# A projection with 128 output rows instead of 64, and small-contraction products in row groups of their own

### What does this kernel compute?

```python
xc = silu(conv(xi) + conv_b)                       # 512 channels x 512 positions
x_dbl = xc @ W_xp                                  # 16 + 2*16 columns
dt_lo, Bm, Cm = split(x_dbl, [16, 32])
delta = softplus(dt_lo @ W_dt + dt_bias)           # contraction over 16
...
h = h * exp(dt_t * A) + (dt_t * u_t) * B_t         # scan over the 512 positions
y = einsum('bdn,bn->bd', h, C_t)
```

### Which lines change?

`W_x` has its 64 columns twice, so `XP` fills 128 rows and `xp_rows` has 128. `W_t` holds each of its four 16 x 128 blocks at the partitions of another group of 32, and each `DT` product reads its own copy of the low-rank rows. `SPREAD` contracts over 32 partitions instead of 64, and its second product reads rows of the second copy. Beside that the convolution stage is split into a stage for each tap (same places in the plan), and the order of drives stands in tables (`STEP_KINDS`, `DRIVE_SPOTS`) that give the same engine, place and order as before; a drive of VectorE in SBUF is provided for, but no step has it. A DMA scratch area is set to 2048.

```diff
-        W_x = sb("W_x", [P, CT, GROUPS * GROUP])
-        W_t = sb("W_t", [GROUP + R, CT // GROUPS, P])
+        W_x = sb("W_x", [P, CT, P])
+        W_t = sb("W_t", [GROUP * (CT - 1) + R, P])
-        xp_rows = sb("xp_rows", [GROUPS * GROUP, L])
+        xp_rows = sb("xp_rows", [P, L])
...
-            for n in range(GROUPS):
-                sp.dma_start(W_t[GROUP * n:GROUP * n + R, :, :],
-                             w_dt.rearrange("r (c g d) -> r c g d", g=GROUPS, d=P)[:, :, n, :]).then_inc(xp_weights_in, 16)
+            for c in range(CT):
+                sp.dma_start(W_t[GROUP * c:GROUP * c + R, :], w_dt[:, c * P:(c + 1) * P]).then_inc(xp_weights_in, 16)
...
-                        last = pe.matmul(bank[0:GROUPS * GROUP, :], W_x[:, c, :], late_u if c == CT - 1 else XC[:, c, :],
+                        last = pe.matmul(bank[:, :], W_x[:, c, :], late_u if c == CT - 1 else XC[:, c, :],
...
-                    n = GROUP * (i % GROUPS)
-                    product(name, i, row, lambda c: W_t[n:n + R, i // GROUPS, :], lambda c: xp_rows[n:n + R, :], 1)
+                    rows = slice(GROUP * i, GROUP * i + R)
+                    product(name, i, row, lambda c: W_t[rows, :], lambda c: xp_rows[rows, :], 1)
...
-                        r = bc_row(pair) + 2 * part + j
-                        last = pe.matmul((y_du if i == 1 else decay_p)[:, j, :], eye[0:GROUPS * GROUP, r:r + 1].to_broadcast([GROUPS * GROUP, P]),
-                                         xp_rows[:, :], start=True, stop=True)
+                        r = bc_row(pair) + 2 * part + GROUPS * GROUP * j + j
+                        rows = slice(GROUP * (r // GROUP), GROUP * (r // GROUP + 1))
+                        last = pe.matmul((y_du if i == 1 else decay_p)[:, j, :], eye[rows, r:r + 1].to_broadcast([GROUP, P]),
+                                         xp_rows[rows, :], start=True, stop=True)
...
-                elif name == "XI":
-
-                    bank, done = wait_filled(dve, name, i, row)
-                    dve.wait_ge(conv_scaled, CT * row + i + 1)
-                    for j in range(1, K):
-                        if j > 1:
-                            dve.wait_ge(conv_step, (K - 2) * (CT * row + i) + j - 1)
...
+                elif name == "TAP":
+
+                    i, j = divmod(i, K - 1)
+                    j += 1
+                    if j == 1:
+                        dve.wait_ge(conv_scaled, CT * row + i + 1)
+                    else:
+                        dve.wait_ge(conv_step, tap_order.index((i, j - 1, row)) + 1)
+                    bank, done = wait_filled(dve, "XI", i, row)
```

More of the change, by code:

```diff
@@ L30 @@
 DECAY_RING = 4
-LEAD = 3
 SKIP_PAIR = 4
@@ L72 @@
     ("XSILU", 3): (None, -43.8, None, None), ("WARM", 1): (-81.9, None, None, None),
-    ("WARM", 2): (-79.7, None, None, None),
+    ("WARM", 2): (-79.7, None, None, None), ("TAP", 0): (None, None, -41.5, None),
+    ("TAP", 1): (None, None, -41.5, None), ("TAP", 2): (None, None, -41.5, None), ("TAP", 3): (None, None, -38, None),
+    ("TAP", 4): (None, None, -38, None), ("TAP", 5): (None, None, -38, None), ("TAP", 6): (None, None, -38, None),
+    ("TAP", 7): (None, None, -38, None), ("TAP", 8): (None, None, -38, None), ("TAP", 9): (None, None, -38, None),
+    ("TAP", 10): (None, None, -38, None), ("TAP", 11): (None, None, -38, None),
 }
@@ L106 @@
     ("DUP", 3): (None, 26.5, None, None), ("VAR", 0): (None, -22.8, None, None),
+    ("TAP", 0): (None, None, -16.4, None), ("TAP", 1): (None, None, -16.4, None),
+    ("TAP", 2): (None, None, -16.4, None), ("TAP", 3): (None, None, -16.4, None),
+    ("TAP", 4): (None, None, -16.4, None), ("TAP", 5): (None, None, -16.4, None),
+    ("TAP", 6): (None, None, -15.9, None), ("TAP", 7): (None, None, -15.9, None),
+    ("TAP", 8): (None, None, -15.9, None), ("TAP", 9): (None, None, -15.9, None),
+    ("TAP", 10): (None, None, -15.9, None), ("TAP", 11): (None, None, -15.9, None),
 }
@@ L138 @@
     ("DUP", 2): (None, 15, None, None), ("DUP", 3): (None, 23.6, None, None), ("VAR", 0): (None, -26, None, None),
+    ("TAP", 0): (None, None, -16.8, None), ("TAP", 1): (None, None, -16.8, None),
+    ("TAP", 2): (None, None, -16.8, None), ("TAP", 3): (None, None, -16.3, None),
+    ("TAP", 4): (None, None, -16.3, None), ("TAP", 5): (None, None, -16.3, None),
+    ("TAP", 6): (None, None, -15.5, None), ("TAP", 7): (None, None, -15.5, None),
+    ("TAP", 8): (None, None, -15.5, None), ("TAP", 9): (None, None, -15.2, None),
+    ("TAP", 10): (None, None, -15.2, None), ("TAP", 11): (None, None, -15.2, None),
 }
@@ L171 @@
     ("DUP", 2): (None, 15.8, None, None), ("DUP", 3): (None, 23.3, None, None), ("VAR", 0): (None, -26.4, None, None),
+    ("TAP", 0): (None, None, -16.4, None), ("TAP", 1): (None, None, -16.4, None),
+    ("TAP", 2): (None, None, -16.4, None), ("TAP", 3): (None, None, -16.4, None),
+    ("TAP", 4): (None, None, -16.4, None), ("TAP", 5): (None, None, -16.4, None),
+    ("TAP", 6): (None, None, -15.3, None), ("TAP", 7): (None, None, -15.3, None),
+    ("TAP", 8): (None, None, -15.3, None), ("TAP", 9): (None, None, -14.5, None),
+    ("TAP", 10): (None, None, -14.5, None), ("TAP", 11): (None, None, -14.5, None),
 }
@@ L217, in banks_of @@
     return fill_at, spare_fills
-POOL_PAIRS = [
[4 rows of a table removed]
+POOL, SBUF, PSUM = "psd"
+STEP_KINDS = [
+    ["ddddpddd", "ddpddddp", "pdpddpdd", "ddpdpdpd"],
+    ["pddpddpd", "dpddpddp", "dpddpddd", "ddpdpdpd"],
+    ["dpdddpdp", "dpddpdpd", "ppdpdddp", "pdddpdpd"],
+    ["dpddpddd", "pddpdpdd", "dddppdpd", "ddpdpddd"],
+]
+DRIVE_SPOTS = [
[4 rows of a table added]
 ]
@@ L239, in mamba_ffn_rows @@
     LAST = NB - 1
-    assert L == 512 and NB == len(POOL_PAIRS) and BC_SLOTS >= PAIRS
+    assert L == 512 and NB == len(STEP_KINDS) and BC_SLOTS >= PAIRS
     plans = (FIRST_PLAN, SECOND_PLAN, THIRD_PLAN, LAST_PLAN)
@@ L258, in mamba_ffn_rows @@
     pe_stages, act_stages, dve_stages, pool_stages = map(stages_of, ENGINES)
+    tap_order = [(i // (K - 1), i % (K - 1) + 1, row) for step in sorted(dve_stages) for name, i, row in dve_stages[step]
+                 if name == "TAP" and i % (K - 1) < K - 2]
     fill_at, spare_fills = banks_of(pe_stages, plans)
-    by_pool = [s % PAIRS in POOL_PAIRS[b][s // PAIRS] for b in range(NB) for s in range(STEPS)]
+    kinds = [kind for row in STEP_KINDS for tile in row for kind in tile]
+    by_pool = [kind == POOL for kind in kinds]
+    in_sbuf = [kind != PSUM for kind in kinds]
     pool_before = [sum(by_pool[:g]) for g in range(NB * STEPS + 1)]
     own_before = [g - pool_before[g] for g in range(NB * STEPS + 1)]
[L271 to L275, removed]
+    ring_steps = [g for g in range(NB * STEPS) if not in_sbuf[g]]
+    ring_before = [g - sum(in_sbuf[:g]) for g in range(NB * STEPS + 1)]
+    before_of, last_in = [], {True: -1, False: -1}
+    for place in in_sbuf:
+        before_of.append(last_in[place])
+        last_in[place] = len(before_of) - 1
+    drives_after, drives_before = {False: {}, True: {}}, {False: {}, True: {}}
+    spots = [STEPS * b + spot for b, row in enumerate(DRIVE_SPOTS) for tile in row for spot in tile]
+    for g, spot in enumerate(spots):
+        at, late = int(spot // 1), int(spot % 1 > 0)
+        (drives_before if late else drives_after)[by_pool[g]].setdefault(at + late, []).append(g)
     ctx = ExitStack()
@@ L562, in stage @@
                     if i == 0:
-                        pe.wait_ge(xp_weights_in, 16 * (1 + GROUPS))
+                        pe.wait_ge(xp_weights_in, 16 * (1 + CT))
                         bank, done = open_bank(name, 0, row)
@@ L785, in stage @@
                     bank, done = wait_filled(act, name, 0, row)
-                    nc.scalar.activation(xp_rows[:, :], bank[0:GROUPS * GROUP, :], ACT.Copy).then_inc(done, 1)
+                    nc.scalar.activation(xp_rows[:, :], bank[:, :], ACT.Copy).then_inc(done, 1)
                 elif name == "SPREAD":
@@ L855, in decays @@
                 use_set(EXP_SET)
-                if by_pool[g]:
+                if in_sbuf[g]:
                     place = decay_p[:, :, :]
@@ L862, in decays @@
                 else:
[L863 to L866, removed]
+                    n = ring_before[g]
+                    place = decay[:, n % DECAY_RING, :, :]
+                    if n >= DECAY_RING:
+                        act.wait_ge(scanned, ring_steps[n - DECAY_RING] + 1)
                 for j in range(2):
@@ L942, in stage @@
                                                 ALU.subtract, ALU.mult).then_inc(xn_made if name == "XN" else xh_made, 1)
-                elif name == "XI":
-                    bank, done = wait_filled(dve, name, i, row)
-                    dve.wait_ge(conv_scaled, CT * row + i + 1)
-                    for j in range(1, K):
-                        if j > 1:
-                            dve.wait_ge(conv_step, (K - 2) * (CT * row + i) + j - 1)
[L950 to L953, removed]
+                elif name == "TAP":
```

(50 more changed lines are left out.)

### Where does the old version spend its time?

How to read it: one execution, slowest core, us unless ns; L and a number is a source line. 1 busy time by engine, 2 the same in 40 slices (tenths; PEclk the granted TensorE clock), 3 DMA queues, 4 the chain that set the end, 5 groups by cost and what they waited for, 6 DMA issues and landing times.

```text
span 505.6 us, 6284 instructions; the slowest of 8 cores (499.9 to 505.6 us)
## 1 busy us (share of the span) xinstructions
PE 474.2 (94%) x2184; PEld 334.0 (66%) x2184; DVE 464.9 (92%) x368; ACT 363.4 (72%) x542; POOL 422.7 (84%) x196
## 2 busy tenths in 40 slices
PE   8999987999999996899999999999998996999996
PEld 6336765686558875495567877668456883666885
DVE  4867989999999999999999899999999999999993
ACT  3687998699988578599868678769889634676330
POOL 1007899589899999969789999999998999999981
PEclk9865887888888899988888888888897997888888
DMA  7669201001389300102268600100388401000001
GB/s 214 202 172 308 84 0 41 1 1 43 75 279 281 116 21 3 41 1 42 47 215 271 196 33 11 41 1 1 64 264 269 133 21 63 0 2 1 1 0 41
DMA packets 16863, 45.50 MB, mean 90 GB/s; under 512 B 1792, under 2 KB 11456, under 8 KB 12992
## 3 DMA queue, kind: packets, MB, share of 16 engines
q1 hardware_dynamic: 16544, 44.85, 29.2%
q10 hardware_dynamic: 288, 0.26, 0.1%
HBM read 39.86 MB, written 5.24 MB: 89 GB/s over the span
## 4 chain that ended last, share of the span: by engine, by line
PE 46%; DVE 18%; ACT 13%; POOL 10%; issue 10%; DMA 1%; POOLq 0%; DVEq 0%; SPq 0%; ACTq 0%
PE y_du L658 13%; PE general L518 12%; DVE h L1055 11%; PE general L525 9%; POOL h L1134 7%; ACT decay L869 4%; DVE CPRE L950 3%; PE general L545 3%; ACT L686 3%; PE general L569 3%; PE general L556 3%; DVE drive L1027 2%; POOL h L1147 2%; ACT decay_p L869 2%; PE decay_p L631 1%
## 5 line engine op out<-in xcount | busy, mean ns | idle before, releaser
L1134 POOL TENSOR_TENSOR h<-h,BC 128x1024 f32<-128x1024 f32 x128 | 299.3, 2359 | 49.2 <-ACT BC L793 31.9
L1055 DVE TENSOR_TENSOR_SCAN h<-decay,drive 128x1024 f32<-128x1024 f32 x83 | 188.8, 2275 | 3.3 <-PE y_du L658 1.9
L658 PEld LDWEIGHTS y_du<-eye,h 128*128 128x128 f32 x1024 | 134.0, 155 | 47.7 <-issue 23.2
L658 PE MATMUL y_du<-eye,h 128*128 128x128 f32 x1024 | 150.8, 303 | 12.7 <-POOL h L1134 8.0
L869 ACT ACTIVATE decay<-DELTA,negA 128x511 f32<-128x511 f32 x170 | 111.7, 710 | 1.4 <-DVE h L1055 1.2
L1027 DVE TENSOR_TENSOR drive<-y_du,BC 128x1024 f32<-128x1024 f32 x83 | 102.1, 1230 | 9.0 <-DMA BC<-rows_out 1.7
L1055 DVE TENSOR_TENSOR_SCAN h<-decay_p,h 128x1024 f32<-128x1024 f32 x43 | 98.0, 2279 | 1.7 <-ACT decay_p L869 1.3
L869 ACT ACTIVATE decay_p<-DELTA,negA 128x511 f32<-128x511 f32 x86 | 55.6, 679 | 21.9 <-DVE h L1055 21.8
L1147 POOL TENSOR_TENSOR h<-YGT,BC 128x1024 f32<-128x1024 f32 x23 | 54.4, 2364 | 12.7 <-PE y_du L658 12.7
L686 ACT ACT_TABLE_LOAD x46 | 59.0, 1283 | 2.5 <-PEq L1216 1.7
L518 PE MATMUL general<-XNT,W_u 128*128 128x512 f32 x96 | 52.9, 691 | 0.4 <-DVE HG L966 0.4
(11 more groups left out here) (100 smaller groups left out, 430.0 us busy)
## 6 DMA issues: line engine op xcount, KB each, us to landing
BC<-rows_out SPq DMA_DIRECT2D x30, 1024.0 KB, 7.3
XHT<-out SPq DMA_DIRECT2D x4, 512.0 KB, 4.2
out<-XHT SPq DMA_DIRECT2D x8, 256.0 KB, 2.2
CPRE<-x SPq DMA_DIRECT2D x3, 512.0 KB, 9.5
out<-CPRE SPq DMA_DIRECT2D x3, 512.0 KB, 3.1
W_in<-w_in SPq DMA_DIRECT2D x2, 512.0 KB, 8.4
rows_out<-xp_rows SPq DMA_DIRECT2D x8, 128.0 KB, 3.4
HG<-w_gate SPq DMA_DIRECT2D x1, 768.0 KB, 7.5
```

The lines of the kernel that those rows point to most:

```text
L658: last = pe.matmul(yT[:, t * P:(t + 1) * P], h[:, (STEPS * b + s) % H_RING, j, t * P:(t + 1) * P], eye[:, :], is_transpose=True, start=(pa ...
L1055: nc.vector.tensor_tensor_scan(h[:, g % H_RING, :, :].rearrange("p a b -> p (a b)"), decayed.rearrange("p a b -> p (a b)"), driven.rearran ...
L1134: nc.gpsimd.tensor_tensor(hs, hs, BC[:, n, 2:2 + hs.shape[1], :], ALU.mult).then_inc(weighted, 1)
```

### What were the times without the change?

| what | value |
| --- | --- |
| time, median of 3 runs | 507.07 us (506.39 to 508.17) |
| span of the profiled execution (core 2, the slowest; all cores 499.9 to 505.6) | 505.6 us |
| PE / DVE / ACT / POOL busy, share of the span | 94% / 92% / 72% / 84% |
| `SPREAD` products, L631, 16 matmul instructions | 13.6 us busy |
| step projections `DT`, L518 on `xp_rows`, 32 instructions | 587 to 1187 ns each |
| `XP`, L569, 32 instructions | 18.9 us busy |
| copy of `xp_rows`, L786, 4 times | 587 ns mean |
| convolution taps, L950, 48 times | 748 ns median |

### What was expected?

TensorE's spreads were taken to hold up ScalarE and GpSimd at the start of the first batch row; of 2.3 us gained there, some 1.4 to 2 reach the middle: 507.07 - 1.6 = 505.5 us, range 503.5 to 507.6 us.

### Did it help?

The kernel now needs 0.62% less time.

| | before | changed |
| --- | --- | --- |
| median of the timed runs | 506.79 us (506.39 to 508.17) | 503.68 us (502.88 to 505.04) |
| ratio | | 0.9938, 95% interval 0.9918 to 0.9959 |
| profiled execution: span of the slowest core | 505.6 us | 502.0 us (core 4; its time 503.78 us) |
| DVE / ACT / POOL busy | 464.9 / 363.4 / 422.7 us | 464.7 / 363.4 / 422.7 us |

The kernel is faster by 3.1 us (by the interval, 2.1 to 4.2 us), and no engine but TensorE is busy for a shorter time. What changed is when the work is done. The median over the 8 cores of the end of the rows' copy `xp_rows` is the same in both (25.12 and 25.13 us), but the two cores shown, the slowest of each execution, are 0.32 us apart there: the copy ends at 25.49 us on core 2 before and at 25.17 us on core 4 of the changed kernel.

A forecast was written before the change was run, and what follows sets the result against it.

The forecast's parts named there:

- Products in different row groups run side by side: Start of the first batch row: a spread's two products, in groups 0 and 2, take about 1.9 us instead of 3.75.
- It is the third and fourth spread that count: Start of the first batch row: GpSimd's second weighting and ScalarE's copy of Z behind it gain 2.3 us.
- VectorE gains nothing at once: VectorE's drive at 47.15 us waits for a B/C transfer, and the transfers start no earlier; its gain comes later, through ScalarE.
- Of 2.3 us some 1.4 to 2 reach the middle of the kernel: Loaded middle of the kernel: some 1.4 to 2 us of the start's 2.3 us arrive; a little may be lost again.
- The bound of 1.4 us: From 60 to 75 us, where ScalarE is full: VectorE's idle time, 15.00 - 13.62 = 1.4 us.
- The step projections gain nothing, wider weights and more bytes cost a few tenths at most: Other step projections stand between full-array products, gaining nothing; wider weights and 128 KB more cost a few tenths at most.
- The strongest way to the other side: Second and third taps: 32 VectorE waits cost 1.6 us, transfer wait swallows the gain: 508.6 us; slower by over 0.3%: 0.08.

### Why was the prediction right?

The prediction was 505.5 us, a gain of 1.6 us, with a range from 503.5 to 507.6 us; measured were 503.68 us and a gain of 3.1 us. The direction, the place and the mechanism were right. One term was sized too small, and TensorE's clock, which moved too, was not in the sum.

- *Products in different row groups run side by side, so a spread of 3.75 us takes about 1.9.* Right: it took 2.08 us, and this is the main cause of the 3.1 us. With both products of a spread in one row group, and the whole rest of the change kept, the spread took 3.75 us again and the kernel 1.0009 times the time before (0.9993 to 1.0025); with the kernel before given the spreads and their projection alone, it took 0.9945 times (0.9924 to 0.9965), against 0.9938 for the whole change. The smaller contraction is not the reason: 32 rows and 64 rows cost 3.75 us alike when they share a group. The Trainium skill, "TensorE: Matmul & The Clock Gate", in "Measured speedup vs the span model", has 3.07 times for four products of 32 rows by 512. This case has two products, and they give 3.75 / 2.08 = 1.8 times.
- *It is the third and fourth spread that count, by way of ScalarE and GpSimd, 2.3 us.* Right. The second weighting started 2.4 us earlier counted from the rows' copy (15.6 against 18.0 us, medians of the cores), and with the first two spreads put back into shared row groups the gain was whole, 0.9935 times the time before (0.9913 to 0.9957).
- *VectorE gains nothing at once, because its drive waits for a B/C transfer.* Right in the main: its wait there grew from 1.35 to 3.09 us, and the end of the fifth scan moved by 0.2 to 1.0 us only in the three kernels with a fourth spread of 2.08 us (the changed one, and those with only a part of the change). The scan ahead of that wait had ended 1.8 us earlier.
- *Of 2.3 us some 1.4 to 2 reach the middle of the kernel, and a little may be lost there.* This is the term that was mis-sized: the sum took 1.6 us. VectorE's scans were ahead by 0.6 us at the 5th, 1.9 us at the 10th, 2.4 us at the 17th and 2.7 us at the 33rd (medians of the cores, from the rows' copy), and nothing was lost behind. The bound of 1.4 us was VectorE's idle time from 60 to 75 us alone, and VectorE took up lead on both sides of that window as well: on the slowest cores its idle time from 48 to 95 us fell from 4.35 to 1.28 us, and over the 8 cores, in the same stretch behind the rows' copy, from 3.5 to 2.5 us. The wait for the transfer did not cost VectorE the gain, it only put it off: GpSimd kept its lead, 2.2 to 2.8 us at every weighting from the second to the 16th, and VectorE took it over later, as it had been waiting for its partners. The opposite dose agrees: with the fourth spread made longer by 5.25 us the kernel took 6.0 us more (4.3 to 7.6), though VectorE had 3.09 us of waiting for a transfer at that place.
- *No term of the sum stands for a change of TensorE's clock.* It changed: the granted clock left 0.50 (1.2 GHz) 18.1 us behind the rows' copy instead of 21.3 (medians of the cores), and 23.8 us behind it with the longer fourth spread. In all three that is after dense matmuls had started, which the spread lets in sooner or later. On one core of the changed kernel it rose only at 26.6 us, and the 17th scan ended there at 74.2 us, against 69.7 to 71.6 us on the other seven. So a part of the gain may have come by way of the clock; how much was not tested.
- *The step projections gain nothing, wider weights and more bytes cost a few tenths at most.* Held, within the interval, by the kernel with both products in one group, which has all of that and measured 1.0009 (0.9993 to 1.0025). A kernel with 64-row spreads and all the rest of the change measured 0.9978 (0.9964 to 0.9991), though its spread took 3.75 us too and its 33rd scan ended with that of the kernel before (131.9 us behind the rows' copy). Why these two differ by 0.3% is not settled. So of the gain of 0.6% some 0.2% might belong to the rest of the change; the kernel with the spreads' part alone (0.9945, 0.9924 to 0.9965) does not call for it, but its interval does not exclude it.
- *The strongest way to the other side: 32 more waits on VectorE at 0.05 us each, which would give 508.6 us.* The sum is 507.07 + 1.6 = 508.7 us. The waits are there, 307 semaphore instructions against 275 in the traces, but they pass unseen: the gap before a second or third tap is 0.035 us in both kernels, and all gaps before the 48 taps together are 2.9 us against 3.1 on the slowest cores. A wait that is long satisfied was handled while the tap ahead of it ran: one of them stands at 14.29 us for 0.02 us, within a tap from 14.27 to 15.02 us.

### What carries over to other kernels?

A pair of small-contraction products can be brought near half its time by placing the two in different row groups (here 2.08 us instead of 3.75), even where that means computing their input twice in a product that streams the same columns anyway. Shrinking the contraction in place gave nothing: 32 rows and 64 rows both took 3.75 us. When a start-up step is made shorter and the fullest engine does not move at once because of another wait, follow its partners: if it later waits for them, it can take their lead over, so look at its idle time over all of the stretch in which it depends on them, not over one window of it. Look also at what else starts earlier on TensorE, as its clock may follow. Then look at the chain of waits again: on the slowest core it left the spreads for the transfers through HBM and for VectorE, which stood idle for only 0.45 us from 60 to 75 us. A still shorter spread has little left to win there; that was not tested.

### What did the runs show of the hardware?

Matmuls of different row groups did not start in the order of the program. PE's timeline of the changed kernel, the step projections in groups 0 and 1 (`general` and `drive`) and the first spread behind them (`decay_p`):

```profile
25.53 0.81 PE L561 MATMUL general<-xp_rows,W_t 16*128 16x512 f32 x1
25.53 0.81 PE L561 MATMUL drive<-xp_rows,W_t 16*128 16x512 f32 x1
25.55 0.81 PE L675 MATMUL decay_p<-xp_rows,eye 32*128 32x512 f32 x1
26.17 0.69 PE L561 MATMUL general<-xp_rows,W_t 16*128 16x512 f32 x1
26.18 0.69 PE L561 MATMUL drive<-xp_rows,W_t 16*128 16x512 f32 x1
26.19 1.20 PE L675 MATMUL decay_p<-xp_rows,eye 32*128 32x512 f32 x2
...
27.22 0.69 PE L675 MATMUL decay_p<-xp_rows,eye 32*128 32x512 f32 x1
```

Each product shows as two instructions. The trace has the semaphore increment on the `decay_p` instruction that started at 26.19 us, so this is the second half of the product that is issued last, the one in row group 2; its first half is the one at 25.55 us. The product issued first, in group 0 behind a step projection, started only at 26.69 us and its second half at 27.22, ending at 27.91. The product with the increment was over at 26.88 us (ends of matmuls are modelled in the profile), but the increment took effect at 27.94 us, behind the end of the product that was issued first. So one increment on the last product did tell of both. The order is the same on core 2 of the same execution. The Trainium skill, "TensorE: Matmul & The Clock Gate", in "The mechanism", has matmuls in program order at their start as well as at their end and builds the single increment on it. This trace shows another order of starts, and agrees on the increment.
